# Perceiver block on eight cores: the mean of the first attention as two accumulated products, with a new order of the first stage

## The chip, the cores and the metric

The kernel runs on the 8 cores of one Trainium2 chip. Each core computes two of the sixteen batches from its own inputs and a copy of the weights; the cores exchange nothing. The metric is the device time of the slowest core, in microseconds.

## The reference

Seven stages follow one another on `x` (16 batches, 64 tokens, 256 channels), with a context of 1601 keys of 192 channels for each batch. What matters here is the first one. For each batch there are four heads of 64 queries; with the context's weights folded into the query, each score is a product of a query with a raw context row.

```python
q = layernorm(x) @ Wq                    # 4 heads of 32
s = q_h @ (ctx @ Wk_h).T / sqrt(32)      # 64 x 1601 for each head
top = the 32 largest scores of each row
p = softmax over those 32, zero elsewhere
m = mean of p over the 4 heads, by masks # 64 x 1601
ct = (m @ ctx) @ Wv                      # the context that each token gets
```

The kernel takes this sparse form of the attention. `ct` then scales and shifts (FiLM) a normalized `x`, which goes through a long convolution over the 64 tokens (a diagonal state space whose kernel is computed from its parameters) and a feed-forward layer. Then come a self-attention with rotary positions, a mixture of 8 experts, a second cross-attention of 16 heads over the same context, a sparse self-attention and a last feed-forward layer.

## The kernel before

`perceiver` writes one instruction stream for each engine, by hand, and orders them with semaphores (`S[...]`). The stages are called A to G: `pe_A`, `act_A`, `dve_A` and `pool_A` are TensorE's, ScalarE's, VectorE's and GpSimd's share of the first. Every engine works through its list in the written order, so an instruction that waits holds all behind it. SyncE issues the loads in the order of the `block.sync` function.

Stage A has three strands.

- **Four units of scores.** `UNITS` is 4: unit `r` is batch `r // 2`, heads `2 (r % 2)` and the next. `score(r)` makes 128 x 1601 scores in four banks of PSUM (unit 1 in banks 4 to 7, the others in 0 to 3), `copy(r)` on ScalarE brings them to `scores[r % 2]`. `topk(r)` on VectorE finds the 32 largest in four rounds of MAX8 and MATCH_REPLACE8; what is left, with the found ones replaced by a very low number, is in `rest[r % 2]`. `exps_all(r)` puts the exponentials of all over `scores`, `exps_rest(r)` those of the rest over `rest` and sums the 32. GpSimd's `prob(r)` subtracts the second from the first (for unit 3 VectorE does the first 1024 columns). `row_scale(r)` makes the diagonal matrix `rowdiag` of the reciprocal sums, which `mean(r)` on TensorE uses to average the heads and turn the result: 13 products with up to 128 keys each, in banks 4 and 5, two units accumulating into one batch. `gather(b)` multiplies the mean with the context.
- **Keys of stage E.** 16 pieces (`KEY_STEPS`) are made in stages A and B to fill TensorE. `pe_key(n)` makes a piece of 400 columns in two products; ScalarE copies its high part as bf16 (`kv_hi`), TensorE subtracts it again (`pe_key_low`) and ScalarE copies the rest (`kv_lo`). The bank of a piece comes from `KEY_BANK`; a bank is taken again only when its low part is copied.
- **The kernel of the convolution.** GpSimd and VectorE raise complex numbers to powers (`cmul`), from a turn angle and its sines, which ScalarE makes; `turn_powers`, `lag_products` and `kernel_dft` on TensorE, each with a copy on ScalarE, end in `kfreq`.

The order on TensorE in stage A, where most of the change lies, and the main lines of the two products that it rebuilds:

```python
for n in range(9):
    pe_key(pe, mm, n)
pe.wait_ge(S["kv_lo"], 7)
mean(0)
score(3)
pe_key(pe, mm, 9)
pe_key(pe, mm, 10)
mean(1)
```

Stage B (`pe_B`) begins with the products of FiLM in and FiLM out (L1010), the transform (L1016), key 13, and the inverse transform (L1023). In stage E, `scores_piece` (L1398) makes the scores whose maxima VectorE takes (L1595), `scores_turned` (L1425) those for the softmax, in half steps `c2` of two chunks of 124 keys, and `attend` (L1446) multiplies with the values.

## Time and profile before

| what | value |
|---|---|
| median of 3 runs | 314.65 us (312.98 to 314.94) |
| profiled execution | 313.84 us |
| its span on the slowest core (6) | 312.3 us |
| spans of the other cores | 303.0 to 310.4 us |
| mean granted clock of TensorE, core 6 | 0.918 |
| busy: TensorE, VectorE, ScalarE, GpSimd | 273.4, 178.4, 126.9, 76.9 us |

The span reaches from the first to the last instruction of a core. In the profile PE is TensorE, PEld its weight loads, DVE VectorE, ACT ScalarE, POOL GpSimd and SP SyncE; L550 is line 550 of the kernel, and a line can be that of a helper (L342 is every plain copy of ScalarE). A product in f32 is two MATMUL instructions. A granted clock of 1.00 is 2.4 GHz, 0.50 is 1.2 GHz. Times are counted from the start of the span.

### The profile page before, as it was taken

The numbers are of one execution on the slowest core, as the hardware profiler recorded it, in microseconds if no ns is written. First come the engines' busy times: TensorE is split into PE (matmuls) and PEld (weight loads), VectorE is DVE, ScalarE is ACT, GpSimd is POOL, SyncE is SP. The second block draws the span as 40 slices with busy tenths as digits, with TensorE's granted clock in tenths as the row PEclk, the third lists the DMA queues.
The fourth block names the chain that finished last, engine by engine and source line by source line (L and its number), as shares of the span: only waits on it lengthen the run. The fifth ranks groups of instructions, "written<-read, shape, count | busy, mean of one in ns | idle before, by whom it ended". The sixth has DMA issues, their size and how long they took to land.

```text
span 312.3 us, 6323 instructions; the slowest of 8 cores (303.0 to 312.3 us)
## 1 busy us (share of the span) xinstructions
PE 273.4 (88%) x2663; PEld 198.8 (64%) x2663; DVE 178.4 (57%) x372; ACT 126.9 (41%) x244; POOL 76.9 (25%) x123
## 2 busy tenths in 40 slices
PE   8599979989999898977999989598999988968792
PEld 8244536656888666856878875266666848826582
DVE  4669999699983033134536437966888131384203
ACT  4146474257651233522432024235565803267030
POOL 1659987697361000010000040200000000000000
PEclk9789995699997899995999999759999999989979
DMA  7997000000634595998011059500000007000000
GB/s 172 266 357 284 9 0 0 0 3 0 188 157 145 181 211 102 205 249 353 8 41 65 0 201 336 128 2 2 5 5 2 6 0 271 2 0 0 0 2 17
DMA packets 11591, 31.04 MB, mean 99 GB/s; under 512 B 3653, under 2 KB 7753, under 8 KB 10539
## 3 DMA queue, kind: packets, MB, share of 16 engines
q1 hardware_dynamic: 11268, 30.37, 33.2%
q8 instruction: 21, 0.34, 0.5%
q10 hardware_dynamic: 296, 0.28, 0.3%
q14 instruction: 6, 0.05, 0.1%
HBM read 25.38 MB, written 0.13 MB: 82 GB/s over the span
## 4 chain that ended last, share of the span: by engine, by line
PE 54%; DVE 18%; ACT 8%; issue 6%; DMA 6%; POOL 3%; SPq 3%; ACTq 0%; POOLq 0%; DVEq 0%
PE PS L550 5%; DVE keys_region L1595 4%; PE PS L1398 4%; PE PS L1425 4%; PE PS L1446 3%; DMA z_region<-keys_region 3%; DVE z_region L844 3%; DVE z_region L841 3%; SPq L1842 3%; PE PS L1920 3%; ACT z_region L342 3%; PE PS L408 3%; ACT keys_region L342 3%; DMA z_region<-in_ssm 3%; PE PS L1921 2%
## 5 line engine op out<-in xcount | busy, mean ns | idle before, releaser
L377 POOL TENSOR_TENSOR bn<-bn,mhalf 128x1 f32<-128x1 f32 x10 | 6.2, 621 | 177.3 <-DVE bn L359 177.3
L342 ACT ACTIVATE z_region<-PS 128x256 f32<-128x256 f32 (+9 forms) x42 | 24.3, 618 | 44.5 <-PE PS L381 18.4
L1595 DVE TENSOR_REDUCE keys_region<-PS 128x1 f32<-128x401 f32 (+1 forms) x64 | 33.8, 570 | 8.9 <-PE PS L1398 8.4
L342 ACT ACTIVATE keys_region<-PS 128x400 bf16<-128x400 f32 (+8 forms) x48 | 21.2, 480 | 35.4 <-PE PS L409 20.8
L1551 ACT ACTIVATE keys_region<-PS 124x1024 f32<-124x1024 f32 (+1 forms) x28 | 26.6, 964 | 20.1 <-PE PS L1425 19.9
L841 DVE MAX8 z_region<-z_region 128x8 f32<-128x1601 f32 x16 | 29.2, 1827 | 3.6 <-PE PS L550 2.2
L844 DVE MATCH_REPLACE8 z_region<-z_region 128x1601 f32<-128x1601 f32 x16 | 29.0, 1811 | 0.0
L342 ACT ACTIVATE values_region<-PS 124x256 f32<-124x256 f32 (+2 forms) x28 | 11.9, 429 | 30.5 <-PE PS L456 27.1
L1398 PE MATMUL PS<-z_region,keys_region 97*64 97x400 bf16 (+1 forms) x128 | 21.5, 377 | 1.8 <-DVE keys_region L1595 0.8
L1425 PE MATMUL PS<-keys_region,z_region 100*64 100x128 bf16 (+2 forms) x416 | 18.2, 234 | 1.3 <-ACT keys_region L342 1.2
L527 PE MATMUL PS<-z_region 128*128 128x512 f32 (+1 forms) x32 | 16.6, 604 | 3.1 <-DMA z_region<-in_ctxT 3.1
L1425 PEld LDWEIGHTS PS<-keys_region,z_region 100*64 100x64 bf16 (+2 forms) x416 | 15.0, 118 | 4.3 <-ACT keys_region L342 2.0
L550 PEld LDWEIGHTS PS<-z_region 128*128 128x128 f32 (+1 forms) x104 | 16.6, 253 | 1.5 <-issue 1.5
L455 PE MATMUL PS<-wv,z_region 128*124 128x256 f32 (+1 forms) x52 | 16.8, 406 | 0.6 <-ACT keys_region L342 0.6
L1446 PE MATMUL PS<-keys_region,values_region 124*17 124x64 f32 (+1 forms) x832 | 17.2, 224 | 0.0
L1920 PE MATMUL PS<-z_region,w_region 128*128 128x128 f32 x84 | 16.5, 278 | 0.6 <-ACT z_region L342 0.6
L550 PE MATMUL PS<-z_region 128*128 128x64 f32 (+1 forms) x104 | 16.7, 338 | 0.0
L1921 PE MATMUL PS<-z_region,w_region 128*128 128x128 f32 x84 | 16.2, 275 | 0.0
L408 PE MATMUL PS<-z_region,wk 128*128 128x400 f32 (+1 forms) x32 | 15.4, 565 | 0.9 <-ACT keys_region L342 0.8
L456 PE MATMUL PS<-wv,z_region 65*124 65x256 f32 (+1 forms) x52 | 16.0, 388 | 0.0
L532 PE MATMUL PS<-z_region 65*128 65x512 f32 (+1 forms) x32 | 15.5, 567 | 0.0
L1446 PEld LDWEIGHTS PS<-keys_region,values_region 124*17 124x17 f32 (+1 forms) x832 | 12.6, 99 | 4.3 <-issue 3.1
(324 smaller groups left out, 523.3 us busy)
## 6 DMA issues: line engine op xcount, KB each, us to landing
z_region<-keys_region SPq DMA_DIRECT2D x24, 200.1 KB, 4.8
w_region<-in_wD SPq DMA_DIRECT2D x1, 4008.0 KB, 16.9
w_region<-in_wF SPq DMA_DIRECT2D x1, 3072.0 KB, 13.2
z_region<-in_ctx SPq DMA_DIRECT2D x2, 1152.0 KB
w_region<-in_wB SPq DMA_DIRECT2D x1, 2048.0 KB, 9.2
values_region<-in_wG SPq DMA_DIRECT2D x1, 2048.0 KB, 9.9
w_region<-in_wB SPq DMA_DIRECT2D x1, 1792.0 KB
z_region<-in_ctxT SPq DMA_DIRECT2D x2, 800.5 KB, 10.1
```

Source lines behind the costliest of these rows:

```text
L342: return nc.scalar.activation(o, i, ACT.Copy, scale=scale)
L408: mm(o, wk1[:, 0, ms], ctxT[b][:, 0, js], start=True, stop=False)
L550: i_ = mm(PS[0:w, 4 + c // 8, (c % 8) * T:(c % 8) * T + T], rest[hp][:, c * P:c * P + w], rowdiag[b][hp], start=hp == 0 and c % 8 == 0, st ...
L841: own.step(v.max(t8, src))
L844: last = v.match_replace(rest[q], t8, src, LOW)
L1398: i_ = mm(PS[h * T:(h + 1) * T, piece_bank(s, n), 0:js.stop - js.start], eqz[b][0:97, 2 * p + h, :], ekst[b][0:97, p, js], start=True, sto ...
L1425: i_ = mm(PS[k:k + m, 2 * (g % 2) + i, p * P:(p + 1) * P], ekst[b][0:KR, q, at + k:at + k + m], flat(eqz[b][0:KR, 2 * q:2 * q + 2, :]), st ...
L1446: i_ = mm(PS[to:to + HW + 1, 6 + s % 2, at:at + T], eV[b][0:r, c, 2 * PAIRS * half + h, :], eP[g % RING][0:r, i, h * T:(h + 1) * T], start ...
L1551: nc.scalar.activation(eP[g % RING][0:r, 0:n, :], PS[0:r, 2 * (g % 2):2 * (g % 2) + n, :], ACT.Exp).then_inc(S["E_p"], 1)
L1595: v.tensor_reduce(emx[s % 2][:, n // len(PIECES), n % len(PIECES):n % len(PIECES) + 1], PS[:, piece_bank(s, n), 0:js[1] - js[0]], AXX, ALU ...
L1920: mm(out_, lhs[0], rhs[0], start=True, stop=False)
L1921: return mm(out_, lhs[1], rhs[1], start=False, stop=True)
```

## The change

The parts are these.

- **Mean.** `prob` is gone on GpSimd and VectorE. `mean(r)` multiplies the exponentials of all with `rowdiag` and those of the rest with its negative, and lets PSUM add up. `rowdiag` is built from `signed_eye` (GpSimd makes it once) and is twice as wide. The keys are cut in chunks of 124 as in stage E, each in pieces of 64 and 60: 52 products for each unit instead of 13. `copy(r)` for units 2 and 3 waits for `mean(r - 2)`.
- **Order.** TensorE: keys 0 to 2, `mean(0)`, keys 3 to 7, `score(3)`, keys 8 and 9, `mean(1)`, key 10, and key 13 in stage A. ScalarE: `exps_rest(0)` ahead of all keys, keys up to 6, `copy(2)`, `exps_all(1)`, and `copy(3)`, `mean_out(0)`, `exps_all(2)` ahead of key 10. Keys 0 to 13 alternate between banks 7 and 6.
- **Start.** The first batch's turned context is loaded in two parts (1024 columns first). Six warming products before `score(0)`. VectorE's rates are two instructions instead of four, and the angle's absolute value is ScalarE's, as is its scale and shift. The table of the exponential is loaded between the halves of `copy(0)`; MAX8 of unit 0 begins with the first half and is merged from two.
- **Stage B.** The second product of FiLM comes after the transform.
- **Stage E.** The two chunks of `scores_turned` are parted by a `scores_piece`.

```diff
-        KEY_BANK = (4, 6, 7, 4, 6, 7, 4, 6, 7, 6, 7, 6, 7, 7, 4, 5)
-        LOWS_APART = (12,)
+        KEY_BANK = (7, 6) * 7 + (4, 5)
+        LOWS_APART = (12, 13)
...
                 if r == 0:
-                    pe.wait_ge(S["qctx"], 1)
+                    pe.wait_ge(S["qctx"], 2)
+                    stay_warm(WARM_TOO)
                     pe.wait_ge(S["made"], MADE["bias_ones"])
...
+                    if r == 0 and n == 2:
+                        pe.wait_ge(S["ctxT0_rest_in"], 32)
...
                 if r < UNITS - 1:
-                    pe.wait_ge(S["probs"], r + 1)
+                    pe.wait_ge(S["exps"], r + 1)
...
-                for c in range(NJ):
-                    if r == UNITS - 1 and c % 8 == 0:
-
-                        pe.wait_ge(S["probs_last" if c == 0 else "probs"], 1 if c == 0 else UNITS)
-                    w = chunk(c)
-                    i_ = mm(PS[0:w, 4 + c // 8, (c % 8) * T:(c % 8) * T + T], rest[hp][:, c * P:c * P + w], rowdiag[b][hp],
-                            start=hp == 0 and c % 8 == 0, stop=hp == 1, skip_group_check=True)
-                    if c in (7, NJ - 1):
-                        i_.then_inc(S["mean_psum"], 1)
+                for part, src in enumerate((scores[hp], rest[hp])):
+                    for c in range(NJ):
+                        if part and r == UNITS - 1 and c % 8 == 0:
+                            pe.wait_ge(S["exps"], UNITS + c // 8)
+                        for k in range(0, keys_of(c), T):
+                            w = min(T, keys_of(c) - k)
+                            i_ = mm(PS[k:k + w, 4 + c // 8, (c % 8) * T:(c % 8) * T + T],
+                                    src[:, c * EC + k:c * EC + k + w], rowdiag[b][hp][:, part, :],
+                                    start=hp == 0 and part == 0 and c % 8 == 0, stop=hp == 1 and part == 1,
+                                    skip_group_check=True)
+                        if part and c in (7, NJ - 1):
+                            i_.then_inc(S["mean_psum"], 1)
...
-            for n in range(9):
+            for n in range(3):
                 pe_key(pe, mm, n)
-            pe.wait_ge(S["kv_lo"], 7)
             mean(0)
+            for n in range(3, 8):
+                pe_key(pe, mm, n)
             score(3)
+            pe_key(pe, mm, 8)
             pe_key(pe, mm, 9)
+            mean(1)
             pe_key(pe, mm, 10)
-            mean(1)
             turn_powers(0)
...
             lag_products(1)
+            pe_key(pe, mm, 13)
             context_values(0)
             kernel_dft(pe, mm, 0)
+            film_rows(pe, mm, 0)
+            pe_key_low(pe, mm, 13)
             kernel_dft(pe, mm, 1)
-            for f in range(2):
-                film_rows(f)
             mean(3)
...
+            act.wait_ge(S["turn_angle"], 1)
+            nc.scalar.activation(tm[3], tm[2], ACT.Abs).then_inc(S["angles"], 1)
+            nc.scalar.activation(tm[4], tm[2], ACT.Sin, scale=0.5)
             act.wait_ge(S["angles"], 1)
-            nc.scalar.activation(tm[4], tm[2], ACT.Sin, scale=0.5)
-            nc.scalar.activation(tm[5], tm[3], ACT.Sin).then_inc(S["sines"], 1)
-            nc.scalar.activation(small[:, 60:61], ones[:, 0:1], ACT.Exp)
+            nc.scalar.activation(tm[5], tm[3], ACT.Sin, bias=small[:, 61:62], scale=-0.5).then_inc(S["sines"], 1)
...
                 if r >= 2:
-                    act.wait_ge(S["probs"], r - 1)
+                    act.wait_ge(S["mean_psum"], 2 * (r - 1))
...
             copy(1)
-            for n in range(3):
+            exps_rest(0)
+            for n in range(7):
                 act_key(act, n)
-            exps_rest(0)
-            act_key(act, 3)
-            act_key(act, 4)
+            copy(2)
             exps_all(1)
-            act_key(act, 5)
-            act_key(act, 6)
-            copy(2)
             act_key(act, 7)
+            exps_rest(1)
             act_key(act, 8)
-            exps_rest(1)
             act_key(act, 9)
+            copy(3)
+            mean_out(0)
             exps_all(2)
-            copy(3)
             act_key(act, 10)
-            mean_out(0)
...
-            for f in range(2):
+            def film(f):
                 for k in range(2):
                     i_ = mm(PS[:, FILM_BANK[f], :], ctT[:, k, :], wB["film"][:, f, k, :], start=False, stop=k == 1)
                 i_.then_inc(S["B_film_psum"], 1)
+
+            film(0)
+            film_rows(pe, mm, 1)
...
                 i_.then_inc(S["B_dft_psum"], 1)
-            pe_key(pe, mm, 13)
+            film(1)
...
-                    scores_turned(s, c2)
+                    pieces = pieces_of(s, c2)
+                    scores_turned(s, c2, 0)
                     if c2 == NC2 - 1 and s + 1 < len(STAGES):
                         maxima_rows(s + 1)
-                    pieces = pieces_of(s, c2)
-                    for piece in pieces[:2]:
+                    for piece in pieces[:1]:
+                        scores_piece(*piece)
+                    scores_turned(s, c2, 1)
+                    for piece in pieces[1:2]:
                         scores_piece(*piece)
```

## Rows read from the trace of the kernel before

**Rows 1.** The page's first line, and its busy time of TensorE.

```profile
span 312.3 us, 6323 instructions; the slowest of 8 cores (303.0 to 312.3 us)
...
PE 273.4 (88%) x2663; PEld 198.8 (64%) x2663; DVE 178.4 (57%) x372; ACT 126.9 (41%) x244; POOL 76.9 (25%) x123
```

**Rows 2.** Windows of core 6: length, busy time by engine, granted clock, DMA share, GB/s.

```profile
12.00:18.00 6.00, 5.79 (x7) 2.52 (x8) 4.44 (x17) 0.00 (x0) 5.20 (x11) 0.50 1.04 313
...
43.90:46.00 2.10, 0.42 (x3) 0.10 (x2) 2.07 (x3) 2.10 (x4) 1.98 (x5) 0.98 0.00 0
46.00:57.60 11.60, 11.60 (x37) 8.57 (x38) 9.32 (x8) 5.92 (x11) 6.84 (x7) 0.50 0.00 0
71.20:96.90 25.70, 24.54 (x180) 19.96 (x178) 23.33 (x26) 15.34 (x26) 14.77 (x12) 1.00 0.31 105
...
203.00:250.00 47.00, 44.59 (x1301) 31.03 (x1305) 31.97 (x71) 27.58 (x33) 0.00 (x0) 0.93 0.02 4
```

**Rows 3.** Timeline of VectorE, core 6: start, length, operation, idle before it.

```profile
17.81 1.19 DVE L811 TENSOR_SCALAR z_region<-z_region 128x128 f32<-128x128 f32 x1
...
22.54 1.83 DVE L841 MAX8 z_region<-z_region 128x8 f32<-128x1601 f32 x1 [1.04 <-ACT z_region L342]
...
39.68 1.83 DVE L841 MAX8 z_region<-z_region 128x8 f32<-128x1601 f32 x1
...
57.71 1.83 DVE L841 MAX8 z_region<-z_region 128x8 f32<-128x1601 f32 x1 [2.25 <-PE PS L550]
```

**Rows 4.** Timeline of TensorE, core 7, at mean(0).

```profile
48.97 2.90 PE L550 MATMUL PS<-z_region 128*128 128x64 f32 x26
```

**Rows 5.** Timeline of VectorE, core 7, at the start of unit 2.

```profile
55.72 1.82 DVE L841 MAX8 z_region<-z_region 128x8 f32<-128x1601 f32 x1
```

**Rows 6.** Timeline of ScalarE, core 6.

```profile
19.56 1.28 ACT L678 ACT_TABLE_LOAD   x1
...
20.96 1.55 ACT L342 ACTIVATE z_region<-PS 128x1024 f32<-128x1024 f32 x2
...
38.39 1.61 ACT L699 ACTIVATE z_region<-z_region 128x1601 f32<-128x1601 f32 x1
...
65.68 0.90 ACT L342 ACTIVATE keys_region<-PS 128x400 bf16<-128x400 f32 x2 [8.26 <-PE PS L409]
```

**Rows 7.** Timeline of TensorE, core 6.

```profile
12.21 2.04 PE L527 MATMUL PS<-z_region 128*128 128x512 f32 x2 [3.07 <-DMA z_region<-in_ctxT]
...
34.08 0.83 PE L408 MATMUL PS<-z_region,wk 128*128 128x400 f32 x2
...
35.60 0.83 PE L408 MATMUL PS<-z_region,wk 128*128 128x400 f32 x2
...
52.16 5.44 PE L550 MATMUL PS<-z_region 128*128 128x64 f32 x26
...
66.64 0.94 PE L408 MATMUL PS<-z_region,wk 128*128 128x400 f32 x2 [0.82 <-ACT keys_region L342]
...
149.74 2.08 PE L1128 MATMUL PS<-keys_region 128*64 128x64 f32 x64
```

**Rows 8.** Timeline of GpSimd, core 6.

```profile
57.51 3.02 POOL L942 TENSOR_TENSOR z_region<-z_region 128x1601 f32<-128x1601 f32 x1 [4.65 <-ACT z_region L699]
```

**Rows 9.** The chain that ended last, core 6: start, length, what.

```profile
68.42 2.74 PE PS L550 x26
...
96.94 5.34 PE PS L550 x26
102.27 3.27 PE PS L566 x26
...
109.15 3.70 PE PS L1010 x8
...
114.57 0.67 PE PS L408 x2
```

**Rows 10.** Who waited for whom, VectorE, 150 to 256 us: total, times, longest.

```profile
DVE keys_region L1595 <- PE PS L1398: 8.4, 18, 2.1
```

More of the change, by code:

```diff
@@ L277, in perceiver @@
         rowst = z.take(2, 8)
-        rowdiag = [[z.take(T) for _ in range(2)] for _ in range(B)]
+        rowdiag = [[z.take(2, T) for _ in range(2)] for _ in range(B)]
+        signed_eye = z.take(2, T)
         ssm_all, ssm = z.pack(SSM)
@@ L483, in perceiver, with film_rows @@
         FILM_BANK = (1, 3)
-        WARM = 14
-        LAST_CUT = 8 * P
+        WARM, WARM_TOO = 14, 6
+        LAST_CUT = 8 * EC
+        def film_rows(pe, mm, f):
+            pe.wait_ge(S["made"], MADE["film_rows"])
+            pe.wait_ge(S["lag_raw"], f + 1)
+            mm(PS[:, FILM_BANK[f], :], ones[0:1, :], row_of[("film_in", "film_out")[f]], start=True, stop=False)
         def pe_A(pe, mm, mm2):
@@ L763, in act_A @@
             lag_out(1)
+            act_key(act, 13)
             exps_rest(3)
+            act_key_low(act, 13)
             kfreq_out(act, 0)
@@ L794, in dve_A @@
             own.step(v.tensor_scalar(e[:, 0:2], e[:, 0:2], 1.0, None, ALU.add))
+            dve.wait_ge(S["ssm_in"], 16)
+            are, aim = ssm["A"][:, 0, :], ssm["A"][:, 1, :]
+            for o, i_ in ((tm[10], aim), (tm[0], are)):
+                last = v.tensor_tensor(o.rearrange("p (c n) -> p c n", c=2), i_.rearrange("p (c n) -> p c n", c=2),
+                                       e[:, 0:2].unsqueeze(2).to_broadcast([P, 2, NST]), ALU.mult).then_inc(S["rates"], 1)
+            dve.wait_ge(S["rates"], 2)
+            expm1(tm[1], tm[0], tm[6], tm[7], tm[8], tm[8].bitcast(I32))
+            dve.wait_ge(S["made"], MADE["A_half"])
+            own.step(v.reciprocal(tm[9], tm[9]))
             dve.wait_ge(S["maskbias"], 1)
@@ L799, in dve_A @@
                             ).then_inc(S["valid_diag"], 1)
-            dve.wait_ge(S["ssm_in"], 16)
-            are, aim = ssm["A"][:, 0, :], ssm["A"][:, 1, :]
-            for c in range(2):
-                cs = slice(c * NST, (c + 1) * NST)
-                own.step(v.tensor_scalar(tm[0][:, cs], are[:, cs], e[:, c:c + 1], None, ALU.mult))
-                own.step(v.tensor_scalar(tm[10][:, cs], aim[:, cs], e[:, c:c + 1], None, ALU.mult))
-            v.nop().then_inc(S["rates"], 1)
-            expm1(tm[1], tm[0], tm[6], tm[7], tm[8], tm[8].bitcast(I32))
-            dve.wait_ge(S["turn_angle"], 1)
-            own.step(v.scalar_tensor_tensor(tm[3], tm[2], -1.0, tm[2], ALU.mult, ALU.max))
-            v.tensor_scalar(tm[3], tm[3], -0.5, float(np.pi / 2), ALU.mult, ALU.add).then_inc(S["angles"], 1)
-            own.step(v.reciprocal(tm[9], tm[9]))
             dve.wait_ge(S["sines"], 1)
@@ L834, in topk @@
                 q = r % 2
-                dve.wait_ge(S["scores_sb"], r + 1)
+                if r == 0:
+                    dve.wait_ge(S["scores_sb"], 1)
+                    own.mark(v.max(topx[:, q, 0:8], scores[q][:, 0:1024]))
+                dve.wait_ge(S["scores_sb"], r + 2)
                 if r >= 2:
@@ L840, in topk @@
                     t8 = tops[:, q, i * 8:i * 8 + 8]
-                    own.step(v.max(t8, src))
+                    if r == 0 and i == 0:
+                        own.step(v.max(topx[:, q, 8:16], src[:, 1024:J]))
+                        own.step(v.max(t8, topx[:, q, 0:16]))
+                    else:
+                        own.step(v.max(t8, src))
                     if i == 0:
@@ L871, in dve_A @@
             row_scale(r)
-            dve.wait_ge(S["exps"], r + 1)
-            v.tensor_tensor(rest[r % 2][:, 0:LAST_CUT], scores[r % 2][:, 0:LAST_CUT], rest[r % 2][:, 0:LAST_CUT], ALU.subtract
-                            ).then_inc(S["probs_last"], 1)
             dve.wait_ge(S["gains_in"], 16 * 2)
@@ L938, in halves @@
                 return v_.rearrange("p (c n) -> p c n", c=2)
-            def prob(r):
-                pool.wait_ge(S["exps"], r + 1)
-                g.tensor_tensor(rest[r % 2], scores[r % 2], rest[r % 2], ALU.subtract).then_inc(S["probs"], 1)
             wp = [[halves(w_[:, 0, :]), halves(w_[:, 1, :])] for w_ in wsq]
@@ L1056, in act_B @@
             nc.scalar.activation(small[:, 60:61], ones[:, 0:1], ACT.Gelu)
-            for n in range(13, 17):
+            for n in range(14, 17):
                 act_key(act, n)
@@ L1846, in _ @@
             load(first_all[:, FIRST_CUT:], ins["first"][:, FIRST_CUT:], "first2_in")
-            for b in range(B):
-                load(ctxT[b][:, 0, :], ins["ctxT"][b, 0:P, :], f"ctxT{b}_in")
-                load(ctxT[b][0:CD1, 1, :], ins["ctxT"][b, P:CD, :], f"ctxT{b}_in")
+            for js, name in ((slice(0, 1024), "ctxT0_in"), (slice(1024, J), "ctxT0_rest_in")):
+                load(ctxT[0][:, 0, js], ins["ctxT"][0, 0:P, js], name)
+                load(ctxT[0][0:CD1, 1, js], ins["ctxT"][0, P:CD, js], name)
+            load(ctxT[1][:, 0, :], ins["ctxT"][1, 0:P, :], "ctxT1_in")
+            load(ctxT[1][0:CD1, 1, :], ins["ctxT"][1, P:CD, :], "ctxT1_in")
             load(textu8, ins["text_mask"], "gains_in")
```

74 lines of the change are left out of this document (36 added, 38 removed).

## The prediction

> **What bounds the kernel now.** I read the page's head and busy rows first [rows 1]: TensorE is busy 273 of 312.3 us, so a gain must come from TensorE's work or its waits, or from its clock. The profiled execution took 313.84 us, 1.5 us more than its span; the median of the runs is 314.65. I reckon shifts against the span and add them to the median, which lies 0.8 us above the profiled execution. A difference of up to 1% (3.1 us) can't be told from no change here.
>
> All large edits are in the first stage (to 109 us), so I read its windows [rows 2]: TensorE has hardly an idle microsecond from 46 us to 109 us, but at granted clock 0.50 from 46 to 57.6 us. On VectorE's timeline [rows 3] the top-32 search of the four units is one chain: first MAX8 at 22.54, unit 1 from 39.68, unit 2 from 57.71 after 2.25 us of waiting for `mean(0)`, and unit 3 right behind it. On core 6, the slowest, TensorE's order thus sets the start of unit 2. On core 7 `mean(0)` ran at full clock [rows 4] and VectorE didn't wait [rows 5]. What has to be found is when the new order lets unit 2 start, and what stands behind it.
>
> **Start of the chain.** VectorE's two steps between turn angle and sines go, the second of which ended at 19.00 [rows 3]; ScalarE takes Abs at 17.45 instead, and three activations of 0.2 to 0.3 us give sines at about 18.25. The copy of 1024 scores then precedes the table load of 1.28 us [rows 6] instead of following it and ends at 19.2. VectorE's six steps after the sines end at 20.2 (they took 19.64 to 21.5 before). MAX8 over 1024 of 1601 columns is 1.17 us, over the other 577 0.66 us (shares of 1.83, rows 3), and the merge 0.15; the second copy ends at 19.2 + 1.28 + 0.2 + 0.6 = 21.3 and is not late. The first MATCH_REPLACE8 starts at 22.4 instead of 24.54: 2.1 us gained, and unit 0 ends at 35.6 instead of 37.7. The halved context load (landing was waited for 3.07 us, rows 7) and six warming products are hidden behind this on core 6, because turn angle comes at 17.4 whatever they do. They cost at most the issue of two more DMAs at SyncE, which holds nothing that is due before 30 us.
>
> **The price of the new mean.** Before, 26 products with 128 columns of weights take 2.90 us (core 7) or 5.44 us (core 6, half clock) [rows 4, 7]. After, each unit has 2 sources x 26 pieces of at most 64 columns; each product is two instructions in the trace, so 104. Nearest is L1128: 64 instructions of the same shape, alternating over the two column halves, in 2.08 us [rows 7]. That gives 104/64 x 2.08 = 3.4 us at full clock and 6.8 at half. Were the 64-column loads not to overlap, each would take half of a 128-column one (2.74/26 = 0.105 us, rows 9), so 104 x 0.053 = 5.5 us. I take 3.4 because the shape is the same; the bounds are 2.7 (no more than before) and 5.5.
>
> The Trainium skill, "TensorEngine Tiling (Array Packing)", section Tiling Modes, says that changing the tiling mode drains TensorE; each mean would pay that twice. The row of L1128, which comes between products of another tiling, has no idle before it [rows 7]; so no drain is seen there, and by the rule the sum would grow by tenths at most.
>
> **The key exchange, where I expect the loss.** The new mean uses the exponentials themselves, so GpSimd's subtractions of 3.02 us [rows 8] go. That also means `scores` may be overwritten by `copy(2)` only after `mean(0)`, and banks 4 and 5 hold the mean from early on, so the keys alternate over banks 7 and 6 only. With three banks one key starts 1.51 us after the last (34.08, 35.60) [rows 7]; its two products are 1.35 of that (0.67 each, rows 9). With two banks it waits for ScalarE's high and low copies (0.45 each, rows 6): 1.35 + 0.95 + 0.05 = 2.35 us. The one key that already comes on two banks in a row shows the same, 0.82 us of idle before 66.64 on top of 1.51 [rows 7]. In the new order:
> - ScalarE does `exps_rest(0)` ahead of every key copy. It waits for unit 0, 35.6, and takes 2.0 us with its sum (1.61 for the large part, rows 6). The low product of key 0 can't go before 38.1. Keys 0 and 1 are done by 33 to 35 us, so TensorE stands for 3 to 5 us. Idle of 3.07 us stood before the stretch at 0.50 at 12 us [rows 2, 7], and 1.7 us of idle (43.9 to 46.0) before the one from 46 us [rows 2]. So I expect half clock here, at least until `mean(0)` is through.
> - Key 2 starts at 38.9 and ends at 41.6 at half clock. `mean(0)` needs the row scale, at VectorE 35.6 + 2.0 (as 37.7 to 39.68) + 4.5 = 42.1. It runs 42.1 to 48.9 at half clock (45.5 at full).
> - Keys 3 to 6 follow before `copy(2)`: 3 x 2.35, then 1.35 and both copies 0.95 = 9.35, and the copy 1.55 [rows 6]: 59.8. VectorE would be ready for unit 2 at 35.6 + 2.0 + 15.8 = 53.4. So unit 2 starts at 59.8, 2.1 later than now, in spite of the 2.1 gained at the start.
> - From there: `score(3)` with 1601 columns at a key's rate, 4 x 1.35 = 5.4; keys 8 and 9 with the copy between them, 3.9; `mean(1)` 3.4. It ends at 59.8 + 12.7 = 72.5, and `copy(3)` at 74.1, just ahead of VectorE's end of unit 2 at 75.5.
>
> **From mean(1) to mean(3).** Now 25.7 us, TensorE busy 24.5 of them [rows 2], so it is its own sum. Added: key 10, 1.35; key 13 with its low product, 1.5; `mean(2)`, 3.4 for 2.7, 0.7; less one row of FiLM, 0.9. And a new wait: `copy(3)`, `mean_out(0)`, `exps_all(2)` and key 10's copies stand ahead of key 11 on ScalarE, all behind `mean(1)`: 1.55 + 1.1 + 1.63 + 0.95 = 5.2 us, of which TensorE fills 2.4 with key 10 and `turn_powers(0)`; wait 2.8, and 0.4 more before `gather(0)`. Sum 25.7 + 1.35 + 1.5 + 0.7 - 0.9 + 2.8 + 0.4 = 31.5. VectorE is not the bound: in unit 3 it even waits for `exps_rest(2)`, some 4 us, and still ends near 95 us. GpSimd's freed 9 us give nothing, since the turns of powers stand behind keys in TensorE's order. `mean(3)` starts at 104.0 instead of 96.9.
>
> **The end of the stage and stage B.** `mean(3)` and `gather(1)` ran at half clock: 5.34 and 3.27 us [rows 9]. I take 3.4 and 2.5, 2.7 less. The first FiLM product starts at 104.0 + 12.25 - 2.7 = 113.5 instead of 109.15 [rows 9]: +4.4. In B, from there to the end of the inverse transform, now 8.5 us: key 13 goes (1.35), but the second FiLM product moves behind the transform: 1.85 + 0.95 (VectorE) + 1.75 + 1.85 + 1.75 = 8.1. With the low product gone I take -0.5 (bounds 0 and -1.4). The stacking DMAs and stage C follow it one for one.
>
> **Stage E.** Half of the turned scores now comes between two pieces, so VectorE's reductions get their first piece 0.3 us earlier. VectorE waits 8.4 us in all for those pieces [rows 10], but TensorE is busy 44.6 of 47.0 us there [rows 2], so at most 2.4 us can be won; the softmax's products become ready 0.3 us later, which their ring covers. I take -0.5, between -2.4 and +0.5 (28 half steps of which some touch ScalarE's wait).
>
> Sum: +4.4 - 0.5 - 0.5 = +3.4 us: 318.0 us.
>
> **Rivals.**
> - *The clock holds* in the wait before `mean(0)`, as it did for `mean(0)` on core 7 [rows 4]. Then `mean(0)` ends at 45.5, everything behind is 3.4 earlier: 314.6 us. Against it: each pause of this length above was followed by 0.50. 18%.
> - *A second slow stretch*: the new wait of 2.8 us before key 11 is as long as the one at 9 to 12 us, after which the clock was 0.50 for 6.5 us [rows 2]. That costs half of 6.5, 3.2 us: 321.2 us. 18%.
> - *The other side, faster*: VectorE's chain stays the bound, as on core 7 [rows 5]. If the copies return fast enough that a key takes under about 1.7 us, or fewer keys lie ahead of `copy(2)` in effect, unit 2 starts at 53.4 and all that I placed behind it moves by 6.4 us. The first FiLM product is then at 107.1; with B and 1.5 of E, 2.0 + 0.5 + 1.5 below now: 310.6 us. The decisive point is `mean(0)` through by 42.5. Against it: two banks already show over 2.3 us [rows 7]. 17%.
> - *Abs isn't in the table of the sines*, so that two more loads of 1.28 us [rows 6] stand at the start of the chain: the top-32 search starts 0.5 us later than now and everything after it 2.6 later than forecast, 320.6 us. 5%.
>
> **How the numbers follow.** The forecast has 42%; with the mean's bounds (2.7 and 5.5 for 3.4, of which three means lie on the path) and E's it spans 315.5 to 321. Half of it lies above 317.8. Slower by over 1%: 0.23 + 0.18 + 0.05 = 0.47 with rounding; within 1%: the rest of the forecast and most of the held clock, 0.33; faster: the third rival and the edge of the first, 0.20. The range 309.5 to 323 leaves out a tenth at each end.
>
> **What would show it.** TensorE idle for 3 to 5 us before 38 us, then granted clock 0.5 through `mean(0)`; 104 instructions in 3.3 to 3.5 us where the clock is full; key starts 2.3 to 2.4 us apart; unit 2's MAX8 waiting for ScalarE's copy until 59 to 60 us (53.4 would prove the third rival); an idle of 2 to 3 us ahead of key 11; VectorE waiting for ScalarE inside unit 3; the first FiLM product at 113 to 114 us on the slowest core. I would be wrong if the clock fell elsewhere, for which no row tells me more than where it fell this time, or if stage E gave back more than 2 us.

## The result and the profile after

The changed kernel took 332.61 us, the median of 4 runs (329.62 to 351.66), against 314.79 us (312.98 to 319.25) for the kernel before in the same session: a ratio of 1.050, 95% interval 1.041 to 1.059. The profiled execution took 329.62 us. I had forecast 318.0 us in a range of 309.5 to 323.0: the direction was right, the loss was about five times the one that I had added up. In some executions the cores of one die run at a lower granted clock and take longer (here those of 335.07 and 351.66 us); the ratios leave them out and so are not quotients of the medians.

The head of the profile after, which answers to [rows 1]: the span of the slowest core grew from 312.3 to 327.8 us, TensorE's busy time by only 7.8 us.

```profile
span 327.8 us, 6966 instructions; the slowest of 8 cores (317.1 to 327.8 us)
...
PE 281.2 (86%) x2987; PEld 201.5 (61%) x2987; DVE 177.5 (54%) x369; ACT 127.2 (39%) x245; POOL 67.5 (21%) x122
```

Windows of core 0 after, the slowest (length, busy times, granted clock, DMA share, GB/s), for [rows 2]. The clock is at half in two stretches ahead of 65 us, not in one:

```profile
36.40:46.00 9.60, 8.29 (x110) 5.83 (x110) 9.43 (x10) 1.77 (x4) 9.37 (x14) 0.57 0.80 246
46.00:50.00 4.00, 3.18 (x16) 1.60 (x11) 3.93 (x4) 0.90 (x2) 0.71 (x2) 1.00 0.40 127
50.00:65.50 15.50, 13.38 (x23) 5.48 (x21) 7.37 (x10) 8.39 (x14) 14.94 (x26) 0.56 0.00 0
...
76.90:109.10 32.20, 29.18 (x265) 22.60 (x265) 18.17 (x22) 20.11 (x33) 4.84 (x3) 0.95 0.15 34
109.10:123.66 14.56, 10.48 (x143) 8.35 (x142) 0.00 (x0) 2.49 (x8) 0.46 (x1) 0.75 0.84 289
123.66:158.27 34.61, 29.41 (x127) 20.53 (x127) 9.37 (x24) 11.73 (x29) 2.40 (x4) 0.94 0.91 204
```

Timeline of VectorE, core 0, for [rows 3]. MAX8 of unit 0 begins at 18.56, its first MATCH_REPLACE8 at 20.84 instead of 24.54 (core 6 before); unit 1 has kept 3.3 us of that. Then VectorE stands for 7.99 us until ScalarE's copy lets unit 2 start:

```profile
18.56 1.23 DVE L845 MAX8 z_region<-z_region 128x8 f32<-128x1024 f32 x1
...
20.84 1.81 DVE L859 MATCH_REPLACE8 z_region<-z_region 128x1601 f32<-128x1601 f32 x1
...
36.38 1.83 DVE L856 MAX8 z_region<-z_region 128x8 f32<-128x1601 f32 x1
...
60.76 1.83 DVE L856 MAX8 z_region<-z_region 128x8 f32<-128x1601 f32 x1 [7.99 <-ACT z_region L343]
...
78.50 1.83 DVE L856 MAX8 z_region<-z_region 128x8 f32<-128x1601 f32 x1 [1.70 <-ACT z_region L343]
...
88.73 0.16 DVE L835 RECIPROCAL z_region<-z_region 128x1 f32<-128x1 f32 x1 [6.42 <-ACT z_region L708]
```

Timeline of TensorE, core 0, for [rows 4, 7, 9]. L408 is the first product of a key, L417 its low part, L558 the mean, L576 the gather:

```profile
36.42 0.52 PE L417 MATMUL PS<-keys_region,minus 128*128 128x401 bf16 x1 [3.64 <-ACT keys_region L343]
...
41.59 4.60 PE L558 MATMUL PS<-z_region 128*64 128x64 f32 x104 [0.69 <-DVE z_region L836]
46.12 0.94 PE L408 MATMUL PS<-z_region,wk 128*128 128x400 f32 x2
...
48.73 0.94 PE L408 MATMUL PS<-z_region,wk 128*128 128x401 f32 x2 [0.82 <-ACT keys_region L343]
...
51.33 1.64 PE L408 MATMUL PS<-z_region,wk 128*128 128x400 f32 x2 [0.82 <-ACT keys_region L343]
...
55.29 1.70 PE L408 MATMUL PS<-z_region,wk 128*128 128x400 f32 x2 [0.65 <-ACT keys_region L343]
...
59.31 1.70 PE L408 MATMUL PS<-z_region,wk 128*128 128x400 f32 x2 [0.66 <-ACT keys_region L343]
...
73.60 3.25 PE L558 MATMUL PS<-z_region 128*64 128x64 f32 x104
...
81.70 1.30 PE L408 MATMUL PS<-z_region,wk 128*128 128x400 f32 x2 [2.03 <-ACT keys_region L343]
...
109.11 3.25 PE L558 MATMUL PS<-z_region 128*64 128x64 f32 x104
115.05 3.58 PE L576 MATMUL PS<-z_region 124*64 124x192 f32 x26 [2.68 <-DMA z_region<-in_ctx]
...
123.66 2.07 PE L1014 MATMUL PS<-w_region,z_region 128*128 128x512 f32 x2 [0.56 <-ACT z_region L343]
...
158.27 1.22 PE L1116 MATMUL PS<-z_region,keys_region 128*128 128x256 f32 x2 [3.55 <-ACT keys_region L343]
```

Read the key starts: 2.61 us apart at full clock (46.12, 48.73, 51.33), each behind a pause of 0.82, then 3.96 and 4.02 apart at half clock. In the kernel before three banks made that 1.51.

SyncE's DMA queue, first of core 6 before, then of core 0 after (start, time in issue). The second load of the context takes 14.35 us to issue instead of 1.06:

```profile
6.68 10.61 SPq L1842 DMA_DIRECT2D z_region<-in_ctx  x2
17.33 0.22 SPq L1842 DMA_DIRECT2D rows<-in_rows  x1
...
79.53 1.06 SPq L1842 DMA_DIRECT2D z_region<-in_ctx  x2
80.71 0.33 SPq L1842 DMA_DIRECT2D z_region<-in_wC  x1
```

```profile
7.95 24.74 SPq L1854 DMA_DIRECT2D z_region<-in_ctx  x2
32.74 4.84 SPq L1854 DMA_DIRECT2D rows<-in_rows  x1
...
90.92 14.35 SPq L1854 DMA_DIRECT2D z_region<-in_ctx  x2
105.39 4.77 SPq L1854 DMA_DIRECT2D z_region<-in_wC  x1
```

From core 6 before to core 0 after: the first FiLM product 14.5 us later (109.15, 123.66), from there to stage C 1.5 us longer (33.09, 34.61), the rest 0.5 us shorter. The sum is the 15.5 us of the spans. On this pair all but 1 us of the loss thus lies ahead of the first FiLM product. One core alone can mislead, so the experiments are also read by the median of the eight cores of the profiled execution: first FiLM product 105.4 us before and 116.9 after, from there to stage C 32.6 and 36.1. By that median 3.4 us of the loss lie behind the first FiLM product.

The second stretch at half clock that core 0 shows (51.4 to 65.1 us) struck only it and core 2. The other six cores made keys 3 to 7 at full clock, with the same pauses.

### The profile page after: what moved, and what is told of

The parts are those of the page before. It is cut to its first block, busy times and chain, and to the rows that moved or that the text cites. A ratio compares the mean times of both kernels' runs of the same rounds, so it can differ in the third digit from the quotient of the medians.

```text
span 327.8 us, 6966 instructions; the slowest of 8 cores (317.1 to 327.8 us)
## 1 busy us (share of the span) xinstructions
PE 281.2 (86%) x2987; PEld 201.5 (61%) x2987; DVE 177.5 (54%) x369; ACT 127.2 (39%) x245; POOL 67.5 (21%) x122
## 4 chain that ended last, share of the span: by engine, by line
PE 50%; DVE 21%; DMA 11%; ACT 7%; issue 6%; SPq 3%; POOL 1%; POOLq 0%; DVEq 0%; ACTq 0%
DMA z_region<-in_ctx 7%; PE PS L1405 4%; PE PS L1455 4%; PE PS L408 4%; ACT keys_region L343 3%; DMA z_region<-keys_region 3%; PE PS L409 3%; PE PS L1433 3%; DVE z_region L859 3%; ACT z_region L343 3%; DVE keys_region L1607 3%; PE PS L1934 3%; SPq L1854 3%; PE PS L558 2%; PE PS L1935 2%
## 5 line engine op out<-in xcount | busy, mean ns | idle before, releaser
L343 ACT ACTIVATE z_region<-PS 128x256 f32<-128x256 f32 (+11 forms) x42 | 24.1, 618 | 51.5 <-PE PS L379 19.1
L856 DVE MAX8 z_region<-z_region 128x8 f32<-128x1601 f32 x15 | 27.4, 1827 | 10.0 <-ACT z_region L343 9.7
L1405 PE MATMUL PS<-z_region,keys_region 97*64 97x400 bf16 (+1 forms) x128 | 22.7, 381 | 1.3 <-DVE keys_region L1607 0.5
L408 PE MATMUL PS<-z_region,wk 128*128 128x400 f32 (+1 forms) x32 | 17.8, 644 | 6.4 <-ACT keys_region L343 6.4
L1433 PE MATMUL PS<-keys_region,z_region 100*64 100x128 bf16 (+2 forms) x416 | 21.0, 234 | 1.3 <-ACT keys_region L343 1.2
L1433 PEld LDWEIGHTS PS<-keys_region,z_region 100*64 100x64 bf16 (+2 forms) x416 | 16.9, 118 | 5.5 <-ACT keys_region L343 2.0
L409 PE MATMUL PS<-z_region,wk 65*128 65x400 f32 (+1 forms) x32 | 16.9, 616 | 0.0
L558 PEld LDWEIGHTS PS<-z_region 128*64 128x64 f32 (+2 forms) x416 | 13.8, 147 | 2.5 <-DVE z_region L836 1.7
L558 PE MATMUL PS<-z_region 128*64 128x64 f32 (+2 forms) x416 | 14.3, 234 | 0.7 <-DVE z_region L836 0.7
L536 PE MATMUL PS<-z_region 128*128 128x512 f32 (+1 forms) x32 | 14.6, 538 | 0.0
## 6 DMA issues: line engine op xcount, KB each, us to landing
w_region<-in_wF SPq DMA_DIRECT2D x1, 3072.0 KB, 12.9
z_region<-in_wC SPq DMA_DIRECT2D x1, 1412.0 KB, 12.9
```

Of the source, the lines that this page charges most:

```text
L343: return nc.scalar.activation(o, i, ACT.Copy, scale=scale)
L408: mm(o, wk1[:, 0, ms], ctxT[b][:, 0, js], start=True, stop=False)
L409: mm(o, wk1[0:CD1 + 1, 1, ms], ctxT[b][0:CD1 + 1, 1, js], start=False, stop=True).then_inc(S["kv_psum"], 1)
L558: i_ = mm(PS[k:k + w, 4 + c // 8, (c % 8) * T:(c % 8) * T + T], src[:, c * EC + k:c * EC + k + w], rowdiag[b][hp][:, part, :], start=hp == ...
L856: own.step(v.max(t8, src))
L1405: i_ = mm(PS[h * T:(h + 1) * T, piece_bank(s, n), 0:js.stop - js.start], eqz[b][0:97, 2 * p + h, :], ekst[b][0:97, p, js], start=True, sto ...
```

## The experiments

Three suspects stood now: the order of keys and copies with two banks; the context load; the new mean itself. Kernels of one session share the runs of the kernel before. Session 1 (before: 317.14 us) has e1 to e4, session 2 (315.69) a0 and e5 to e7, session 3 (315.37) e8 to e11, session 4 (319.34) e12 to e15. Compare by ratio, not by microseconds of different sessions. For e1_load128, e4_before_E and e14_start_mean there is no ratio.

| kernel | time, us | ratio to before | median first FiLM product, us |
|---|---|---|---|
| a0_changed | 330.41 | 1.048 (1.039 to 1.057) | 115.4 |
| e7_split | 325.70 | 1.036 (1.024 to 1.048) | 115.1 |
| e6_order2_split | 320.17 | 1.016 (1.005 to 1.026) | 111.1 |
| e12_two_banks | 325.43 | 1.031 (1.018 to 1.044) | 112.1 |
| e13_rest_ahead | 319.92 | 1.018 (1.007 to 1.029) | 108.2 |
| e11_start_mean_B | 312.78 | 0.994 (0.990 to 0.998) | 103.9 |
| e8_mean_only | 316.74 | 0.990 (0.981 to 0.999) | 104.1 |
| e9_start_only | 312.26 | 0.990 (0.983 to 0.997) | 106.0 |
| e10_stageB_only | 315.62 | 1.000 (0.995 to 1.005) | 103.6 |
| e15_start_mean_E | 310.04 | 0.982 (0.971 to 0.992) | 104.8 |

### The context load and a first step back in the order

e1 takes the context, the mean and the gather back to chunks of 128:

```diff
-                load(ctxN[0:EC, 0:NJ - 1, :], ins["ctx"][b, 0:(NJ - 1) * EC, :].rearrange("(c p) d -> p c d", p=EC), "ctxN_in")
+                load(ctxN[:, 0:NJ - 1, :], ins["ctx"][b, 0:(NJ - 1) * P, :].rearrange("(c p) d -> p c d", p=P), "ctxN_in")
```

> The changed kernel with the context loaded, averaged and gathered in chunks of 128 keys again (pieces of 64 and 64), all else as changed. Theory (the load in 124 rows runs at 65 to 70 GB/s for 24 us, where before it took a third of that, and gather(1) waits 2.7 us for it, then runs at half clock): the wait at gather(1) is gone, the first FiLM product starts 4 to 6 us earlier than at 123.7, the time falls from 332.6 by 5 to 7 us, to about 326. Rival (the load only fills time in which the engines would wait anyway, and the clock falls all the same): within 2 us of the changed kernel, above 330.

Measured 328.67 us (326.03 to 329.77). That is between the theory's 326 and the rival's 330. The wait ahead of `gather(1)` is gone on every core, but `mean(r)` in pieces of 64 and 64 takes 3.79 us instead of 3.25, and unit 2 still starts at 58.3 to 61.7 us.

e2 is e1 with five keys ahead of `mean(0)` and the exponentials of the rest behind three key copies:

```diff
-            for n in range(3):
+            for n in range(5):
                 pe_key(pe, mm, n)
             mean(0)
...
             copy(1)
-            exps_rest(0)
-            for n in range(7):
+            for n in range(3):
                 act_key(act, n)
-            copy(2)
+            exps_rest(0)
+            act_key(act, 3)
+            act_key(act, 4)
             exps_all(1)
+            copy(2)
```

> As e1_load128, and the order of the keys mended: TensorE makes keys 0 to 4 ahead of mean(0), ScalarE copies keys 0 to 2 ahead of exps_rest(0), and copy(2) comes right after key 4 instead of key 6. Theory (the key exchange on two banks ahead of copy(2), with ScalarE held by exps_rest(0), makes the rest of the loss): unit 2 starts at 53 to 55 us instead of 60.8, no long idle of TensorE at 32 to 36 us, and the time falls by another 5 to 8 us, to 317 to 321. Rival (the doubled products of the mean and the clock are what costs): unit 2 starts earlier, but mean(3) and the end move by under 2 us, 324 to 327.

Measured 320.11 us (316.89 to 325.24), ratio 1.011 (0.997 to 1.026). The time is in the theory's range, and unit 2 starts at 51.3 to 53.0 us, earlier than the theory had it: the order, not the load, had held it back.

e3 is the kernel before with only the context in chunks of 124, e4 the kernel before with only the interleaving of stage E.

> The kernel before with only the context in chunks of 124 keys. Theory (the slow load costs only where gather(1) comes within 24 us of its issue): issued at 73 to 80 us, needed at 98 to 102 us, so 0 to 2 us of waiting, 314.8 becomes 315 to 317. Rival (the loads held behind it on SyncE, of the weights of B and C, are late as well): 318 or more.

e3 measured 315.14 us, ratio 0.996 (0.991 to 1.002). The second load takes 12.9 to 16.3 us to issue here too, but it starts at 71 to 76 us, by the medians 14 us ahead of that in the changed kernel. Only on core 7 does `gather(1)` wait for it, for 1.79 us; in the changed kernel it waits on all eight cores, for 1.5 to 5.1 us. From the first FiLM product to stage C the median grows from 32.6 to 35.0 us; the total does not show it. In the profiled execution the core that ends last (span 313.1) took 32.4 us there.

> The kernel before with only stage E's new interleaving of the turned scores with the pieces. Theory: minus 0.5 us, between minus 2.4 and plus 0.5. Rival (the softmax's products come later and hold TensorE): plus 1 to 2 us.

e4 measured 318.05 us (315.55 to 321.46), within 1% of before; the 0.5 us that I had expected can't be told from this.

Session 2 repeats the changed kernel, and e7 changes only its load, 112 rows and then 12:

```diff
+                src = ins["ctx"][b, 0:(NJ - 1) * EC, :].rearrange("(c p) d -> p c d", p=EC)
+                for p0, p1 in ((0, 112), (112, EC)):
+                    load(ctxN[p0:p1, 0:NJ - 1, :], src[p0:p1], "ctxN_in")
...
-                pe.wait_ge(S["ctxN_in"], 32 * (b + 1))
+                pe.wait_ge(S["ctxN_in"], 48 * (b + 1))
```

> The changed kernel itself, beside the others on one chip. Both theories: 5% over the kernel before (1.041 to 1.059).

> The changed kernel, with the context's load of 124 rows cut in two, of 112 and of 12 rows; nothing else. Theory (a load of 124 rows uses few DMA engines): it lands within 10 us of its issue, gather(1) doesn't wait, the ratio falls by 0.01 to 0.02 against the changed kernel. Rival (124 rows are slow for another reason, as the stride of the rows): the load still takes over 20 us and nothing moves.

e7 measured 325.70 us against 330.41, 1.2 points of ratio. Windows of core 0 in the changed kernel and of core 3 in e7 (the last two numbers are DMA share and GB/s), while the second load of the context is under way, issued from 90.92 and 90.30 us on, and behind it the load of stage C's weights:

```profile
92.00:110.00 18.00, 18.00 (x234) 15.79 (x235) 11.20 (x14) 9.36 (x15) 5.28 (x4) 1.00 0.27 64
```

```profile
92.00:104.00 12.00, 11.73 (x166) 10.45 (x165) 8.73 (x10) 7.17 (x10) 4.14 (x2) 1.00 0.77 221
```

With 124 rows the queue moved 64 GB/s at a DMA share of 0.27, about 4 of 16 engines, with 112 and 12 rows 221 GB/s at 0.77. The Trainium skill, "DMA: Bandwidth & Descriptors", section "Why a DMA increments its semaphore by 16 and not by 1", says that a transfer is spread over the largest number of engines, up to 16, that divides its slowest dimension: 4 for 124, 16 for 112. The trace agrees: a share of 0.27 is 4.3 of 16 engines, and 0.77 can't be had with fewer than 12. From the first FiLM product to stage C e7 takes 34.0 us (median), the changed kernel in the same session 36.9: most of what the load costs is paid there. Ahead of it, no core of e7 waits for the context: from the start of `mean(3)` to the first FiLM product it takes 9.5 us on seven of eight cores and 9.9 on the other, against 10.9 to 18.1 in the changed kernel.

e5 and e6 go further back in the order: `mean(1)` right behind `score(3)`, keys 8 to 10 behind it on both engines; e5 with chunks of 128, e6 with 124 and the load in two parts.

> As e2_order, and mean(1) right behind score(3), copy(3), mean_out(0) and exps_all(2) ahead of keys 8 to 10 on ScalarE. Theory (what is left of the loss is TensorE's and ScalarE's order behind score(3)): unit 3 starts at 68 to 69 us, the first FiLM product 3 to 6 us earlier than in e2_order, the ratio to before 0.98 to 1.00. Rival (the mean's products, 3.8 us for 2.9, and the key exchange on two banks remain as the bound): ratio 1.00 to 1.015, as e2_order.

> As e5_order2_128, but with chunks of 124 keys and the load in 112 and 12 rows as in e7_split. Theory: the means take 3.25 us instead of 3.8, so 1 to 2 us less than e5_order2_128, ratio 0.975 to 0.995. Rival: the second, small load and the one of 113 rows hold gather(0) or gather(1), 1 to 3 us more than e5_order2_128.

e5: 322.57 us, 1.018 (1.009 to 1.027); e6: 320.17 us, 1.016 (1.005 to 1.026). Both came out above all that I had expected of them. So load and order had given 3.2 points of 4.8, and the last 1.6 were open. Both orders still kept the two banks.

### Building up from the kernel before

The next four put parts of the change into the kernel before, whose keys keep three banks. e8 has the new mean alone, and only the order that it forces:

```diff
-            for n in range(9):
+            for n in range(8):
                 pe_key(pe, mm, n)
             pe.wait_ge(S["kv_lo"], 7)
             mean(0)
+            pe_key(pe, mm, 8)
...
-            copy(2)
             act_key(act, 7)
+            copy(2)
```

> The kernel before with only the new mean: two accumulated products for each unit (chunks of 124, the large context load in 112 and 12 rows), no subtractions on GpSimd and VectorE. Keys keep their three banks and their order, but for key 8, which comes behind mean(0), and copy(2), which comes behind the copies of key 7 since it now waits for mean(0). Theory A (the mean is cheap, the loss sits in the key order and the two banks): mean(0) starts at 46 to 48 us, unit 2 at 53 to 57 us on most cores, first FiLM product within 2 us of before, time 312 to 318 us. Theory B (what is left over in the best reordered version, about 1.5%, is the price of the second product and of copy(2) waiting for mean(0)): unit 2 at 58 us or later, first FiLM product 3 to 5 us later, time 318 to 321 us.

> The kernel before with only the edits of the start: the first turned context in two loads, six warming products, Abs on ScalarE, the table load between the halves of copy(0), MAX8 from the first half. Theory A (VectorE's chain sets the first stage on most cores): first MATCH_REPLACE8 at 20.8 to 22.4 us instead of 24.5, units 1 and 2 earlier by 2 to 3 us, time 312 to 314 us, 1 to 2 us under before. Theory B (TensorE's nine keys ahead of mean(0) set unit 2 and what follows): the gain is gone at unit 2, first FiLM product within 1 us of before, time within 0.3% of before.

> The kernel before with only the second product of FiLM behind the transform and key 13 in stage A (its bank 6 instead of 7). As I predicted it: A is 1.5 us longer less a row of FiLM, B 0.5 us shorter: the first FiLM product 0.5 to 1 us later, stage C within 1 us of before, no measurable change (314 to 317 us). Rival: the second FiLM product and its copies on ScalarE stand ahead of keys 14 to 16 and so ahead of the second stacking of keys, which bounds the start of stage C: from the first FiLM product to stage C 34 to 35 us instead of 32.5, time 317 to 319 us.

> The three parts before together (new mean, start, stage B) in the old order of keys with three banks; against the changed kernel this lacks the key order, the two banks, the late copies, the stage E interleaving, and has the load in two parts. If the loss of the changed kernel is its key order with two banks and its load: 311 to 316 us, the start's 2 to 3 us being kept because mean(0) waits no longer for exponentials behind keys. If the second product itself costs: 318 to 321 us.

The mean alone is no loss but a gain of 1% (0.981 to 0.999), and so is the start. Neither gain reaches 2%, and the mean's interval almost touches 1. e8 fits its theory A. e9 fits it in time, and unit 1 starts at 35.6 to 36.6 us instead of 36.8 to 40.2; but its first FiLM product comes at 106.0 us (median), no earlier than in the kernel before (105.4), as theory B had it. Where its 1% is won is not shown. Stage B's edit alone measures 1.000, as expected in time, while the stretch behind it is the rival's: the first FiLM product comes 1.8 us earlier (median), but from there to stage C it takes 35.2 us instead of 32.6. The start of stage C, core 7 of e10, is behind 7.88 us of idle; the copy of ScalarE that ends it had itself waited 8.97 us for the second stacking of keys:

```profile
142.09 1.22 PE L1117 MATMUL PS<-z_region,keys_region 128*128 128x256 f32 x2 [7.88 <-ACT keys_region L342]
```

e11, the three together, is at 0.994. So what the changed kernel loses is its order, its banks and its load; stage E's interleaving, which e11 lacks too, costs nothing visible in e15 below. Two more kernels change e11 in one thing each.

```diff
-        KEY_BANK = (4, 6, 7, 4, 6, 7, 4, 6, 7, 6, 7, 6, 7, 6, 4, 5)
+        KEY_BANK = (7, 6) * 7 + (4, 5)
```

> The three parts start, new mean and stage B in the old order (0.994 of before with three banks), now with the keys alternating over banks 7 and 6 as in the changed kernel: one edit. Theory A (the two banks are the cost): keys come 2.6 us apart instead of 1.5, the eight keys ahead of mean(0) end 7 to 8 us later, mean(0) at 50 us or later, unit 2 at 55 to 58 us, time 316 to 320 us. Theory B (the cost is where exps_rest(0) stands ahead of the key copies and where copy(2), copy(3) stand behind them; banks are hidden behind VectorE): mean(0) within 2 us, time 311 to 315 us.

```diff
             copy(1)
+            exps_rest(0)
             for n in range(3):
                 act_key(act, n)
-            exps_rest(0)
```

> Start, new mean and stage B in the old order with three banks, but exps_rest(0) on ScalarE ahead of all key copies, as in the changed kernel: one edit. Three keys are in their banks by 34 us and TensorE then stands until 38 us. Theory A (the pause is followed by half clock): TensorE idle 3 to 4 us before 38 us, clock 0.5 in what follows, unit 2 at 58 to 61 us on the cores where it does, time 316 to 320 us. Theory B (a pause alone is absorbed, since mean(0) waits for the row scale anyway): unit 2 at 52 to 55 us, time 311 to 315 us.

e12 measured 325.43 us, ratio 1.031; e13 319.92 us, 1.018, in the range of its theory A. Against e11 (0.994) that is 3.7 points for the banks and 2.4 for the exponentials, each alone; by the intervals either is uncertain by more than a point. Their sum, 6.1, is more than the 4.2 points between e11 and e7, so in the changed kernel they overlap. Key starts of e12, core 4 (TensorE's timeline, other lines left out):

```profile
33.63 0.94 PE L408 MATMUL PS<-z_region,wk 128*128 128x400 f32 x2 [0.82 <-ACT keys_region L343]
...
36.23 1.48 PE L408 MATMUL PS<-z_region,wk 128*128 128x400 f32 x2 [0.82 <-ACT keys_region L343]
...
40.04 1.70 PE L408 MATMUL PS<-z_region,wk 128*128 128x401 f32 x2 [0.66 <-ACT keys_region L343]
...
44.07 1.70 PE L408 MATMUL PS<-z_region,wk 128*128 128x400 f32 x2 [0.66 <-ACT keys_region L343]
...
56.14 5.16 PE L558 MATMUL PS<-z_region 128*64 128x64 f32 x104 [0.66 <-ACT keys_region L343]
```

The same kernel in the same execution on core 7, whose clock stayed at 1.00 through all its keys and `mean(0)`:

```profile
33.18 0.94 PE L408 MATMUL PS<-z_region,wk 128*128 128x400 f32 x2 [0.82 <-ACT keys_region L343]
...
38.52 0.94 PE L408 MATMUL PS<-z_region,wk 128*128 128x401 f32 x2 [0.96 <-ACT keys_region L343]
...
41.13 0.94 PE L408 MATMUL PS<-z_region,wk 128*128 128x400 f32 x2 [0.82 <-ACT keys_region L343]
...
46.34 0.94 PE L408 MATMUL PS<-z_region,wk 128*128 128x400 f32 x2 [0.82 <-ACT keys_region L343]
...
48.94 3.25 PE L558 MATMUL PS<-z_region 128*64 128x64 f32 x104 [0.82 <-ACT keys_region L343]
```

And `mean(0)` of e11, with three banks, on core 0, whose clock stayed at 1.00 too:

```profile
44.81 3.24 PE L558 MATMUL PS<-z_region 128*64 128x64 f32 x104 [0.82 <-ACT keys_region L343]
```

These rows are the clearest evidence of the study. Two banks cost 1.1 us a key in pauses; on core 7 that moved `mean(0)` to 48.94, first FiLM product 105.13, span 310.0 us. On core 4 the clock fell to half behind the pauses, keys came 4.0 us apart, `mean(0)` started at 56.14, the first FiLM product at 114.26, span 323.7. The three cores of e11 whose clock held (0, 2 and 6) have `mean(0)` at 44.2 to 44.8 and the first FiLM product at 100.5 to 101.2. So the pauses alone, 6.6 us for six keys, cost some 4 us at the first FiLM product, and the half clock behind them 4 to 9 us more on the seven cores that it struck, first at the fourth to the seventh key. With three banks the clock is not safe either: in e11 it fell on five cores, from 42 to 44 us on, for 7 to 10 us; in e12 it stayed at half for 10 to 24 us. The ratio came out above both theories: theory A had the pauses and not the clock behind them.

In e13 there is one long pause, and the keys behind it, without further pauses, run at half clock as well (core 2; clock 0.50 in the window 35.7 to 48 us):

```profile
35.76 0.51 PE L417 MATMUL PS<-keys_region,minus 128*128 128x401 bf16 x1 [3.37 <-ACT keys_region L343]
36.06 1.54 PE L408 MATMUL PS<-z_region,wk 128*128 128x400 f32 x2
...
39.06 1.54 PE L408 MATMUL PS<-z_region,wk 128*128 128x400 f32 x2
```

How long the clock stays down differs from core to core: 3.4 us on cores 0 and 7 of e13 (first FiLM product 104.8 and 104.4), 6.8 to 17.1 us on the other six (106.4 to 110.4). The granted clock from 29 to 66 us says the same of the two kernels of the case: before 1.00 on seven cores and 0.82 on core 6, after 0.68 on two and 0.86 on six.

Last, start and mean without stage B's edit, and that with stage E's interleaving:

> Start and new mean in the old order with three banks, stage B as before. Each alone measured 0.990. If the two gains add and stage B's edit costs 1 to 2 us where the second stacking of keys bounds stage C: 0.980 to 0.985 of before, 308 to 311 us, 33 us or less from the first FiLM product to stage C. If both gains are the same slack (VectorE's chain no longer the bound once the start is earlier): 0.990, as with stage B's edit 0.994.

> Start, new mean and the interleaving of stage E, old order, three banks. As predicted, E gives 0.5 us (bounds -2.4 to +0.5): within 1 us of the same kernel without it (label e14_start_mean). Rival: the softmax's half steps arrive later and E loses 1 to 2 us.

e14: 314.30 us (310.83 to 337.92); that its gains add can be read only from e15. e15: 310.04 us (306.89 to 318.13) against 319.34 for before, ratio 0.982 (0.971 to 0.992), the lowest ratio of the study, though its interval overlaps those of e8 and e9. From the first FiLM product to stage C they need 32.4 and 32.2 us again (median), so it is stage B's edit that lengthens it to 34.0 in e11. The price depends on what stands ahead: e1 and e2 have that edit too, and take 33.3 and 32.9 us. What stage E's part gives can't be told from these two. Head of e15's profile:

```profile
span 308.2 us, 6968 instructions; the slowest of 8 cores (301.9 to 308.2 us)
...
PE 267.3 (87%) x2987; PEld 197.3 (64%) x2987; DVE 177.4 (58%) x369; ACT 127.0 (41%) x245; POOL 67.7 (22%) x122
```

It executes as many TensorE instructions as the changed kernel, in 267.3 us of busy time instead of 281.2.

## Why the prediction was wrong

The chain of steps was mostly the right one; two of its terms were far too small, one was missing, and one had the wrong sign. Two steps carry most of the miss. On cores 0 and 2, which end last, it is the key exchange behind `mean(0)`, which I took at full clock. On all eight it is the context load, which I did not price. On the six cores whose clock fell only once ahead of 65 us, `mean(3)` starts at 101.9 to 104.7 us, close to my 104.0, and only behind it do they fall back. Core 0 after, against the text:

- **Start of the chain: right in kind, too low.** I gave 22.4 us for the first MATCH_REPLACE8; it came at 20.84. The gain was 3.7 us, not 2.1. I had put the turn angle at 17.45 whatever the edit does; on this core ScalarE took its absolute value at 15.00.
- **Price of the mean: right.** 3.4 us for 104 instructions; measured 3.25 three times at full clock, and 4.60 in `mean(0)`, where I expected 6.8.
- **Pause and half clock ahead of `mean(0)`: right.** TensorE stood 3.64 us before 36.42, and half clock followed. `mean(0)` ended at 46.12, 2.8 us earlier than I had it, since the clock came back inside it.
- **"Keys 3 to 6 follow before `copy(2)`: 3 x 2.35": the step that failed first.** I took the two-bank key at 2.35 us, full clock. It measures 2.61, and on this core, as on core 2, the clock fell again in the third of them: 3.96 and 4.02. From the end of `mean(0)` to unit 2 it took 14.6 us instead of 10.9. That unit 2 nevertheless started at 60.76, near my 59.8, is two errors that cancel.
- **From unit 2 to the end of `mean(1)`: 16.1 us instead of 12.7.** I left out the rest of key 7, which stands ahead of `score(3)` (1.7 us), and `score(3)` ran its first part at half clock (6.9 us for 5.4).
- **`mean(1)` to `mean(3)`: right in sum.** 32.3 us against 31.5. The wait before key 11 was 2.03 us (2.8), VectorE's in unit 3 6.42 us (about 4).
- **`mean(3)` to the first FiLM product: 5.0 us too short.** I took everything at full clock. `gather(1)` waited 2.68 us for its context and it and its successors ran at half. That wait is the missing term: I priced SyncE's part of the change by the two more DMAs of the start, and never priced the context load, whose rows went from 128 to 124 in the same diff. With that load in two parts (e7) the stretch takes 9.5 us, which is what I had forecast.
- **Stage B: wrong sign.** -0.5 predicted, +1.5 on this core, +3.4 by the median of cores. e3 and e7 put 2 to 3 us of that on the load, e10 2.6 us on the edit of stage B alone, which is more than the whole, so the two don't add. On core 7 of e10 the stretch ends with the wait for the stacking of keys ahead of stage C.
- **Stage E: not contradicted.** -0.5 predicted; the stretch from stage C to the end is 0.5 us shorter, no more than noise.

Against the forecast the first FiLM product is thus 10.2 us late: -2.8, +3.7, +3.4, +0.8, +5.0, with 0.1 for rounding. The rival of a second slow stretch named the right mechanism but priced one, before key 11, at 3.2 us; core 0 had three, and the longest was among the keys. The clock did not hold, the faster rival needed keys under 1.7 us, and Abs needed no table load.

The experiments also correct what I believed about causes. I priced the new mean and its order as one package. Put into the kernel before one at a time, the new mean and the start each measure 0.990, and the old order carries both, with stage E's part: 0.982. The order bought nothing, since without it unit 2 starts at 52 to 54 us (e15), behind eight keys on three banks.

What stays open: where the start's 1% is won, and why the mean alone gains 1% though its products are longer (3.25 for 2.90 us); which of its consequences, the free GpSimd or the later `copy(2)`, does it was not separated. Nor is it known why stage B's edit delays the landing of the second stacking: on core 0 the queue issues it as long after the first FiLM product as before (14.3 us, 14.6 before), but by the wait of core 7 it lands some 3 us later. And no run shows why the clock fell on some cores and held on others behind the same pauses.

## What to carry to other kernels

When an edit makes TensorE take turns with another engine over two buffers, add up not only the pause of each turn but the whole stretch at the lower clock; with the same pauses in the same kernel, a core that kept 2.4 GHz reached the first FiLM product 9 us before one that fell to 1.2 (e12). Price every DMA whose shape the diff touches, even if only its row count moves. And split a bundle of edits: here two parts that measured 1% each were hidden under an order, with its two banks, that cost 4% and a load that cost 1%.

## What the runs showed of the hardware

- With a pause of 0.82 to 0.96 us between keys the granted clock fell to 1.2 GHz on 7 of 8 cores of e12, on two of them at the fourth key, on the last two at the seventh. In the changed kernel, with pauses of 0.82 us, it fell among keys 3 to 7 on 2 of 8 cores. Behind one pause of 3.37 us it fell too, and then stayed there for 12 us of unbroken work (e13, core 2); behind 4.16 us it was back after 3.4 us (core 0).
- A mean of 104 instructions takes 3.25 us in pieces of 64 and 60 weight columns and 3.79 us in pieces of 64 and 64. I have no explanation for it.
- With a load of 124 rows of the context the queue moved 64 GB/s (core 0, 92 to 110 us) and was held for 12 to 16 us by the second load and 21 to 29 us by the first; as 112 and 12 rows the second was issued in 1.4 to 1.6 us and the first in 10 to 11 (e7).
